# A graph layer and masked attention in one kernel: the value projection moved from the attention's outputs to the first layer

## What was changed

V = h2 Wv^T is made per chunk in the first layer. After tile 27 of chunk c, TensorE multiplies h2t of chunk c-1 with a two-part f16 copy of Wv^T (24 matmuls); ScalarE writes the f16 high part to `v_hi`, VectorE subtracts for `v_lo`, and does so between its last select and the thresholds of chunk c+1. The DMA stores of h2 go. Wv^T gets a power-of-two scale beside that of the score matrix, so the setup's operations cover two matrices. In the attention the sum over V is the output: VectorE multiplies it by the reciprocal row sum and adds x in one operation per 128 rows, at the first tile of the next chunk. ScalarE's evacuations and copies, and TensorE's transposes and projections, go. The freed PSUM bank becomes a third score bank (chunk 0 still uses two).

```diff
-ST_RING, X_RING, QK_RING = 8, 8, 2
+ST_RING, X_RING, QK_RING = 8, 8, 3
...
+    v_ps = mem.banks[:, 2:4, :].rearrange("p b (t d) -> p (b t) d", d=D)
+    last_v_ps = mem.banks[:, 0:2, :].rearrange("p b (t d) -> p (b t) d", d=D)
...
-        def store_values(c):
-            sp.wait_ge(h2_hi, c + 1)
-            sp.wait_ge(h2_lo, c + 1)
-            sp.dma_start(v_hi[:, bass.ds(c * TC, TC), 0:D], h2_st[:, 0, :, :]).then_inc(v_stored, 16)
-            sp.dma_start(v_lo[:, bass.ds(c * TC, TC), :], h2_st[:, 1, :, :]).then_inc(v_stored, 16)
...
+        def value_low(c, bank=v_ps):
+
+            dve.wait_ge(v_hi_done, c + 1)
+            nc.vector.scalar_tensor_tensor(v_lo[:, bass.ds(c * TC, TC), :], bank, 1.0 / H_SCALE,
+                                           v_hi[:, bass.ds(c * TC, TC), 0:D], ALU.mult, ALU.subtract)\
+                .then_inc(v_lo_done, 1)
...
+            if not first:
+                value_low(c - 1)
             if more:
                 thresholds(c + 1)
                 transpose_chunk(c + 1)
...
+            setup.then(nc.vector.tensor_single_scalar(scales[:, 2:3], scales[:, 0:1], H_SCALE, ALU.mult))
+            setup.then(nc.vector.reciprocal(exp_scale[:, :], scales[:, 2:3]))
+            nc.vector.tensor_scalar(wv_sp[:, :, 0, :], wv_f, scales[:, 1:2], None, ALU.mult)
+            setup.then(nc.vector.tensor_scalar(a_sp[:, :, 0, :], a_f, scales[:, 0:1], None, ALU.mult))
+            setup.then(nc.vector.scalar_tensor_tensor(wv_sp[:, :, 1, :], wv_f, scales[:, 1:2], wv_sp[:, :, 0, :],
+                                                      ALU.mult, ALU.subtract))
+            nc.vector.scalar_tensor_tensor(a_sp[:, :, 1, :], a_f, scales[:, 0:1], a_sp[:, :, 0, :],
                                            ALU.mult, ALU.subtract).then_inc(setup_done, 1)
...
+        def value_high(c, bank=v_ps):
+
+            act.wait_ge(v_done, c + 1)
+            nc.scalar.activation(v_hi[:, bass.ds(c * TC, TC), 0:D], bank, ACT.Copy, scale=1.0 / H_SCALE)\
+                .then_inc(v_hi_done, 1)
...
                 copy_h2t(c - 1)
+                value_high(c - 1)
             mlp_in(c)
...
-                pe.wait_ge(setup_done, 2)
+                pe.wait_ge(setup_done, 1)
+            else:
+                pe.wait_ge(v_lo_done, c)
...
+        def value_rows(c, bank=v_ps):
+
+            pe.wait_ge(h2_copied, DH * (c + 1))
+            pe.wait_ge(act_ready, HB * (c + 1))
+            for t in range(TC):
+                n = 0
+                for h in range(DH):
+                    for s, u in ((0, 0), (0, 1), (1, 0)):
+                        last = nc.tensor.matmul(bank[:, t, :], h2t[:, h, s, bass.ds(c * CH + t * P, P)],
+                                                wv_sp[:, h, u, :], start=(n == 0), stop=(n == 5))
+                        n += 1
+            last.then_inc(v_done, 1)
...
+                if k == V_AT:
+                    value_rows(c - 1)
             gather_rest(c)
             prep_chunk(c + 1)
             mlp(c)
...
-    qk_ps = [mem.banks[:, i, :] for i in (2, 3)]
-    m_ps = [mem.banks[:, i, :] for i in (6, 7)]
-    TAIL_PS = [m_ps[1], m_ps[0]] + qk_ps
+    qk_ps = [mem.banks[:, i, :] for i in (2, 3, 7)]
+    m_ps = mem.banks[:, 6, :]
...
+    def qk_bank(c, k):
+
+        return qk_ps[k % 2] if is0(c) else qk_ps[k % QK_RING]
+
+    def masked_before(c, k):
+
+        if is0(c):
+            return k - 1
+        return KT * c + (k - QK_RING + 1 if k >= QK_RING else k % QK_RING - 1 if k < 2 else -2)
 
...
-                last = nc.vector.tensor_single_scalar(r_sum[:, t, 0:1], pv_ps[t][:, D:D + 1], TINY, ALU.max)
+                last = nc.vector.tensor_scalar(r_sum[:, t, 0:1], pv_ps[t][:, D:D + 1], TINY, scales[:, 1:2],
+                                               ALU.max, ALU.mult)
             rs_seq.then(last)
-            nc.vector.reciprocal(r_sum[:, :, 1], r_sum[:, :, 0]).then_inc(rs_ready, 1)
+            rs_seq.then(nc.vector.reciprocal(r_sum[:, :, 1], r_sum[:, :, 0]))
             rs_seq.end()
 
-        def add_x2(c, t, bank=m_ps[1]):
-            dve.wait_ge(proj_done, TC * c + t + 1)
-            if t == 0:
-                dve.wait_ge(x2_loaded, 16 * (c + 1))
-                if not is0(c):
-                    dve.wait_ge(out_stored, 16 * c)
-            nc.vector.tensor_tensor(o_out[:, t, :], bank[:, D:2 * D], x2_in[:, t, :], ALU.add)\
-                .then_inc(out_ready, 1)
+        def outputs(c):
+            sums(c)
+            dve.wait_ge(x2_loaded, 16 * (c + 1))
+            if not is0(c):
+                dve.wait_ge(out_stored, 16 * c)
+            for t in range(TC):
+                nc.vector.scalar_tensor_tensor(o_out[:, t, :], pv_ps[t][:, 0:D], r_sum[:, t, 1:2], x2_in[:, t, :],
+                                               ALU.mult, ALU.add).then_inc(out_ready, 1)
...
-                    sums(c - 1)
+                    outputs(c - 1)
                 if more2 and k - 2 in T_AT:
                     split_t(c + 2, T_AT.index(k - 2))
-                proj_at = PROJ_AT if more else LAST_PROJ_AT
-                if not first and k - 1 in proj_at:
-                    add_x2(c - 1, proj_at.index(k - 1))
...
+            if k == 20:
+                value_low()
...
-        sums(NC - 1)
-        for t in range(TC):
-            add_x2(NC - 1, t, TAIL_PS[t])
+        outputs(NC - 1)
...
-        def evacuate(c):
-            act.wait_ge(rs_ready, c + 1)
-            if not is0(c):
-                act.wait_ge(o_tr, TC * c)
-            for t in range(TC):
-                nc.scalar.activation(o_n[:, t, :], pv_ps[t][:, 0:D], ACT.Copy, scale=r_sum[:, t, 1:2])\
-                    .then_inc(o_ready, 1)
-
-        def copy_ot(c, t, bank=m_ps[1]):
-            act.wait_ge(o_tr, TC * c + t + 1)
-            if bank is m_ps[1] and not (is0(c) and t == 0):
-                act.wait_ge(proj_done, TC * c + t)
-            nc.scalar.activation(o_t[:, t, :, :], bank[:, 0:D].rearrange("p (h q) -> p h q", h=DH), ACT.Copy)\
-                .then_inc(o_copied, 1)
-
...
+                if k == 0 and not is0(c):
+                    pe.wait_ge(out_ready, TC * (c - 1) + t + 1)
...
-        def transpose_o(c, t, bank=m_ps[1]):
-            pe.wait_ge(o_ready, TC * c + t + 1)
-            if bank is m_ps[1] and not (is0(c) and t == 0):
-                pe.wait_ge(out_ready, TC * c + t)
-            for h in range(DH):
-                last = nc.tensor.transpose(bank[:, h * P:(h + 1) * P], o_n[:, t, h * P:(h + 1) * P], ident[:, :])
-            last.then_inc(o_tr, 1)
-
-        def project(c, t, bank=m_ps[1]):
-            pe.wait_ge(o_copied, TC * c + t + 1)
-            for h in range(DH):
-                last = nc.tensor.matmul(bank[:, D:2 * D], o_t[:, t, h, :], wvt[:, h, :],
-                                        start=(h == 0), stop=(h == DH - 1))
-            last.then_inc(proj_done, 1)
-
...
+            if k == 18:
+                value_rows()
...
+        scores(1, 2)
+        values_there()
...
-        transpose_o(NC - 1, 0, TAIL_PS[0])
-        for t in range(TC):
-            if t + 1 < TC:
-                transpose_o(NC - 1, t + 1, TAIL_PS[t + 1])
-            project(NC - 1, t, TAIL_PS[t])
```

More of the change, by code:

```diff
@@ L44 @@
 TR_H2_AT = [20, 23]
+V_AT = 27
 EARLY = 2
@@ L125, in __init__ @@
         self.exp_scale = self.sb("exp_scale", [P, 1], F32)
-        self.wvt = self.sb("wvt", [P, DH, D], F32)
+        self.wv_sp = self.sb("wv_sp", [P, DH, 2, D], F16)
+        self.scales = self.sb("scales", [P, 4], F32)
         self.big = self.sb("big", [P, self.BIG], U8)
@@ L216, in layer0 @@
     wq_sb, wk_sb, wv_sb, a_f = (act_t[:, i, :].rearrange("p (h d) -> p h d", h=DH) for i in range(4))
+    wv_f = wq_sb
     b2_sb = hid_t[0:1, 0, 0:D]
     j_int = hid_t[:, 1, 0:KT].bitcast(I32)
-    a_abs = sb("a_abs", [P, 4], F32)
-    sc = sb("sc", [1, 4], F32)
+    w_max = scales[:, 0:2]
+    sc = sb("sc", [1, 6], F32)
     res_ps = mem.banks[:, 0:2, :]
@@ L229, in layer0 @@
     wvt_ps = mem.banks[:, 3, :].rearrange("p (h d) -> p h d", h=DH)
-    m_ps = mem.banks[:, 4, 0:P + 1]
+    m_ps = mem.banks[:, 4, 0:2 * P + 2]
+    v_ps = mem.banks[:, 2:4, :].rearrange("p b (t d) -> p (b t) d", d=D)
+    last_v_ps = mem.banks[:, 0:2, :].rearrange("p b (t d) -> p (b t) d", d=D)
     b2_ps = mem.banks[:, 5, 0:D]
@@ L253, in layer0 @@
     ln2_ready, h2_relu, h2_hi, h2_lo = sem("ln2_ready"), sem("h2_relu"), sem("h2_hi"), sem("h2_lo")
-    h2_tr, h2_copied, v_stored = sem("h2_tr"), sem("h2_copied"), sem("v_stored")
+    h2_tr, h2_copied = sem("h2_tr"), sem("h2_copied")
+    v_done, v_hi_done, v_lo_done = sem("v_done"), sem("v_hi_done"), sem("v_lo_done")
     def rows(t, c):
@@ L333, in chunk @@
             sp.dma_start(x_in[:, :, :], rows(x, c)).then_inc(xin_loaded, 16)
-            if not first:
-                store_values(c - 1)
             if more2:
@@ L603, in chunk @@
                 transpose_chunk(c + 1)
-        setup = Chain(dve, setup_chain, 7)
```

(111 more changed lines are left out.)

33 lines of the change are left out of this document (12 added, 21 removed).

## What the kernel has to compute

```python
h = maximum(layernorm(x), 0)
_, idx = top_k(adj, 16)                 # the first 16 neighbours of each row
hidden = h + h[idx].sum(1) / 16
x = x + relu(hidden @ W1 + b1) @ W2 + b2
h = maximum(layernorm(x), 0)            # h2 below
q, k, v = h @ Wq.T, h @ Wk.T, h @ Wv.T
scores = where(adj.T, q @ k.T, -1e30)
attn = where(adj.T, softmax(scores, 1), 0)
out = x + attn @ v
```

## The kernel as it stood

| | |
|---|---|
| time, median of 3 | 1297.33 us (1295.03 to 1298.73) |
| profiled execution, its span | 1294.8 us |
| TensorE busy | 1153.8 us (89%) |
| VectorE busy | 1181.1 us (91%) |
| ScalarE, GpSimd busy | 648.0 us (50%), 534.3 us (41%) |
| chain that ended last | TensorE 57%, VectorE 23%, issue 13% |
| VectorE, 128x1024 f32 from PSUM plus SBUF (L568) | 1,217 ns each |
| ScalarE, 128x1024 from PSUM to f16 (L699) | 1,024 ns each |
| TensorE f32 projection, 128x256 (L1319) | x128, 380 ns each from start to end |
| TensorE f32 transpose of the sum (L1313) | x64, 283 ns each from start to end |

### Its profile

How to read it: one execution, slowest core, us unless ns; L and a number is a source line. 1 busy time by engine, 2 the same in 40 slices (tenths; PEclk the granted TensorE clock), 3 DMA queues, 4 the chain that set the end, 5 groups by cost and what they waited for, 6 DMA issues and landing times.

```text
span 1294.8 us, 20924 instructions
## 1 busy us (share of the span) xinstructions
PE 1153.8 (89%) x6801; PEld 702.2 (54%) x6801; DVE 1181.1 (91%) x1701; ACT 648.0 (50%) x903; POOL 534.3 (41%) x419
## 2 busy tenths in 40 slices
PE   0668697987979899979999999999999999989988
PEld 0324253533535355436666666666666656656776
DVE  8998989999999973999999989989989989999894
ACT  5755452636355322225555555555555555455495
POOL 5424433527253320014444434434434434444386
PEclk9979898989989899999999999999999999999999
DMA  9965261634525020210000200100100100100101
GB/s 227 226 172 131 82 138 57 162 79 115 134 93 129 33 62 28 66 49 25 26 26 20 61 19 24 57 16 24 57 16 24 57 16 24 57 25 17 42 1 49
DMA packets 86366, 86.32 MB, mean 67 GB/s; under 512 B 3873, under 2 KB 78898, under 8 KB 86322
## 3 DMA queue, kind: packets, MB, share of 16 engines
q1 hardware_dynamic: 86322, 85.75, 25.3%
HBM read 68.96 MB, written 12.58 MB: 63 GB/s over the span
## 4 chain that ended last, share of the span: by engine, by line
PE 57%; DVE 23%; issue 13%; ACT 2%; DMA 2%; POOL 2%; DVEq 1%; SPq 0%; POOLq 0%; ACTq 0%
PE banks L1273 18%; PE banks L791 8%; PE banks L1285 7%; PE banks L1289 7%; PE banks L1287 7%; DVE small L558 6%; DVE small L1081 4%; DVE small L510 4%; PE banks L821 3%; PE banks L831 3%; PE banks L1319 2%; POOL small L1028 1%; DVE small L1107 1%; DMA adj_pair<-in_adj 1%; DVE adj_pair L1057 1%
## 5 line engine op out<-in xcount | busy, mean ns | idle before, releaser
L1028 POOL TENSOR_TENSOR small<-small 128x512 f16<-128x512 f32 x256 | 330.7, 1297 | 414.8 <-ACT small L1202 398.0
L1273 PE MATMUL banks<-small,h2t 128*128 128x512 f16 x1536 | 369.7, 380 | 19.9 <-DVE big L1069 17.8
L1196 ACT ACTIVATE small<-small,exp_bias,exp_scale 128x512 f32<-128x512 f32 x256 | 207.5, 811 | 266.8 <-DVE small L1107 266.8
L791 PE MATMUL banks<-small,big 128*128 128x512 f16 x1024 | 259.1, 409 | 64.0 <-DVE small L558 62.0
L1285 PE MATMUL banks<-v_hi,small 128*128 128x257 f16 x1024 | 280.7, 274 | 4.2 <-ACT rows_c L1210 3.6
L1289 PE MATMUL banks<-v_hi,small 128*128 128x257 f16 x1024 | 280.4, 274 | 0.0
L1287 PE MATMUL banks<-v_lo,small 128*128 128x256 f16 x1024 | 280.0, 273 | 0.0
L1081 DVE TENSOR_TENSOR small<-small,big 128x512 f32<-128x512 f32 x248 | 269.3, 1086 | 0.5
L1273 PEld LDWEIGHTS banks<-small,h2t 128*128 128x128 f16 x1536 | 147.9, 98 | 169.7 <-DVE big L1069 31.7
L1107 DVE TENSOR_TENSOR small<-big,small 128x512 f32<-128x512 f32 x256 | 230.3, 910 | 3.1 <-DVE small L1100 3.0
L558 DVE SCALAR_TENSOR_TENSOR small<-small,j_col,big 128x512 f16<-128x512 f32 x256 | 209.2, 877 | 16.5 <-ACT small L677 13.5
(11 more groups left out here) (126 smaller groups left out, 887.6 us busy)
## 6 DMA issues: line engine op xcount, KB each, us to landing
adj_pair<-in_adj SPq DMA_DIRECT2D x32, 512.0 KB, 3.5
big<-in_adj SPq DMA_DIRECT2D x32, 512.0 KB, 9.2
adj_pair<-in_adj SPq DMA_DIRECT2D x64, 256.0 KB, 2.7
h2t<-in_x SPq DMA_DIRECT2D x8, 512.0 KB, 10.0
h_scratch<-big SPq DMA_DIRECT2D x8, 512.0 KB, 7.3
small<-h_scratch SPq DMA_DIRECT2D x8, 512.0 KB, 11.8
rows_a<-in_x SPq DMA_DIRECT2D x8, 512.0 KB, 4.7
x_scratch<-rows_b SPq DMA_DIRECT2D x8, 512.0 KB, 3.2
```

Source lines behind the costliest of these rows:

```text
L791: last = nc.tensor.matmul(res_ps[:, h, :], h_j[:, k, s, h * P:(h + 1) * P], st[:, k % ST_RING, :], start=(k == 0 and s == 0), stop=False)
L1028: nc.gpsimd.tensor_tensor(p_lo[:, slot, :], p_32[:, slot, :], p_hi[:, slot, :], ALU.subtract)\
L1196: nc.scalar.activation(p_32[:, slot, :], p_32[:, slot, :], ACT.Exp, bias=exp_bias[:, :], scale=exp_scale[:, :])\
L1273: last = nc.tensor.matmul(qk_ps[k % QK_RING][:, :], h2t[:, h, s, k * P:(k + 1) * P], t_q[:, h, u, :], start=(n == 0), stop=(n == 5))
```

## Measured

The edit cost 2.0% of the run time.

The changed kernel took 1324.18 us (median; 1321.05 to 1324.90) against 1297.58 us before: ratio 1.0203, 95% interval 1.0187 to 1.0218, about 2% slower, with the interval on both sides of 2%. The profiled executions spanned 1321.7 us and 1294.8 us.

The account below looks back on a forecast made before the run. VectorE and TensorE were to set the pace by turns in the first layer, both full in the attention. First layer +41, attention and tail -17: +24, less a few us for slack, gave 1318 us, range 1302 to 1333.

Parts of the forecast that it names:

- The chain that was forecast: First layer: V's matmuls, ScalarE's copy and VectorE's subtraction delay the next selects by 5.7 us, in six chunks: +34 us.
- the slack that was there: First layer, before: VectorE done by 282.81, ahead of ScalarE's release of the next selects at 284.50.
- the chunk that the prediction read: First-layer chunk before the change: selects end at 275.21, tile 27 near 277.4, next selects released at 284.50.
- The last two values: End of the first layer: the last two chunks' values add about 5 us of TensorE.
- dropped a few us: Whole kernel: a few us taken off the sum of +24, as some of the delay may find slack.
- The second weight's setup: Setup for the first layer: about 2 us more of VectorE.
- the eight projections and eight transposes of a chunk: Attention: their removal saves TensorE 2.6 us per chunk, at 0.22 us a projection and half for a transpose.
- VectorE's pace would keep part of this gain: Attention: VectorE, busy 33.30 of 34.00 us, leaves 1.5 us gained in each of seven chunks: -11.
- The end: Last attention chunk, which lacks masks, gives 2 us, and the tail 4.

## Review

### Why the prediction held in its total, and where its terms were off

**The main cause: VectorE stood at a wait in front of work that did not need it.** The changed kernel is 26.6 us slower (1324.18 against 1297.58). VectorE's subtraction for `v_lo` waits for ScalarE's high part of V, 47.2 us in seven waits of up to 7.1, and in six of them the thresholds and transposes of the next chunk stand behind it. With only this subtraction put behind the thresholds and transposes, the kernel took 1294.76 us: 29.4 us came back, and a chunk of the first layer fell from 65.0 to 58.9 us. Nothing else was changed. That is about half of what the stretch up to the attention's first maxima (VectorE's reduction of the running maxima, once per attention chunk) had grown by (51.7 us in the profiled runs, of which 26.6 came back); the 25.1 that stay are near TensorE's own time for V, eight times 2.62 us, or 21.0. With 20 of the 24 matmuls of V left out and the wait left where it was, the kernel took 1304.06 us, 20.1 us less, near the 17.6 us that 20 matmuls of 0.11 us are in eight chunks. The attention and the end give back 24.8 us, about what V itself costs, so that the wait is left as the loss. As the Trainium skill has it (Perfetto Trace Analysis, "Tensor Engine Instruction (MATMUL, LD_WEIGHTS)"), the execution queues of VectorE, ScalarE and GpSimd are strictly first in, first out; this trace agrees: the thresholds start at 300.59 us, right behind the subtraction that was held until 299.44, and with the subtraction moved away they start as soon as the selects are done.

**The chain that was forecast is the one measured; its length was short by a third.** The prediction let the tile before V end 2.2 us behind the last select, added 2.6 us of matmuls, 1.1 of ScalarE and 1.3 of VectorE, took off the slack that was there, and came to 5.7 us per chunk (its addends as written give 5.6). Measured were 8.1. The matmuls (2.62) and the subtraction (1.22) were right. Off were:

- The turn from the last select to the next chunk's first: 16.5 us after, and 9.9 before on average, +6.6. VectorE goes on 1.5 us after TensorE's last matmul of V, not 1.1, and then the first select waits 0.65 us for the transposes, which was not in the sum. TensorE comes to V 3.0 us behind the last select, not 2.2; but that costs little, since the 2.2 was read in a chunk in which TensorE was early. In four of the six chunks before, it was as late as after, and there the slack was larger by as much (2.5 to 2.7 us instead of 1.7).
- The selects themselves: +1.5 us a chunk, put at nothing. The adjacency loads are waited for 8.5 us instead of 3.5 in total, 0.8 a chunk; what the rest is stays open.

**TensorE's granted clock moves this wait, but it is not what the change did.** In the chunk shown, 12 gather matmuls on the way to V took 5.04 us; the same ones took 3.71 in the chunk that the prediction read. In both TensorE had stood idle for 4.49 us, then made 4 matmuls and waited again for 0.95 and 0.64 us. The stretches after (first) and before (second); the columns are stretch, length, busy time of TensorE, its loads, VectorE, ScalarE and GpSimd, then the granted clock, DMA share and GB/s:

```profile
283.40:288.40 5.00, 4.91 (x13) 1.77 (x14) 5.00 (x9) 1.17 (x2) 0.08 (x1) 0.53 0.00 0
```

```profile
266.70:270.40 3.70, 3.67 (x15) 1.55 (x16) 3.70 (x6) 1.11 (x2) 0.02 (x1) 0.73 0.73 230
```

A mean of 0.53 is almost wholly the lower of its two levels (1.2 of 2.4 GHz); before, the clock rose sooner in the same stretch. But four other chunks before took 4.66 to 5.04 us for these matmuls, and the six after took 4.88 to 5.15. The kernel with two score banks, whose first layer is the changed kernel's, had both in one run. Two of its chunks, TensorE and then VectorE:

```profile
410.84 5.07 PE L809 MATMUL banks<-small,big 128*128 128x512 f16 x12 [0.99 <-DVE small L553]
...
475.41 3.52 PE L809 MATMUL banks<-small,big 128*128 128x512 f16 x12 [0.65 <-DVE small L553]
```

```profile
426.83 1.23 DVE L576 SCALAR_TENSOR_TENSOR v_lo<-banks,v_hi 128x1024 f32 x1 [7.09 <-ACT v_hi L715]
...
489.85 1.23 DVE L576 SCALAR_TENSOR_TENSOR v_lo<-banks,v_hi 128x1024 f32 x1 [5.88 <-ACT v_hi L715]
```

So 1.55 us of slower matmuls lengthen the wait by 1.2 us. Why the clock rises sooner in some chunks than in others is open.

**The smaller terms of the first layer.** The last two values were put at 5 us and cost 6.1: from VectorE's addition of the MLP result in the last chunk, of which the rows of before and after follow, to the first maxima it is 98.3 us before and 104.4 after.

```profile
469.48 1.23 DVE L568 TENSOR_TENSOR rows_b<-banks,rows_a 128x1024 f32<-128x1024 f32 x1 [6.15 <-PE banks L831]
```

```profile
515.04 1.22 DVE L563 TENSOR_TENSOR rows_b<-banks,rows_a 128x1024 f32<-128x1024 f32 x1 [5.39 <-PE banks L851]
```

From the last transposes to this addition the kernel gained 5.5 us (23.3 before, 17.7 after): so much of the six chunks' 48.6 us found slack, as the prediction had allowed when it dropped a few us. The second weight's setup was put at 2 us and cost 1.4 (the loop's first transposes start 2.5 us later, 1.1 of which the kernel was late before the setup). Its work was larger: 1.04 us of it fell into a wait of VectorE for GpSimd that stood there before.

**The gain in the attention was undercounted, because f32 matmuls were counted as single rows.** The prediction took the eight projections and eight transposes of a chunk as 2.6 us of TensorE. In the trace they are 4.35: a row of four f32 matmuls lasting 0.87 us is two calls, not four. An f16 matmul of 256 columns costs 0.11 us and an f32 one 0.43, four times as much. The Trainium skill (FP8 and Floating Point Precision, "TensorE Precision Notes") says that true FP32 takes four passes through the array; by that rule an estimate of 0.44 us comes out of the 0.11, and the trace agrees. Giving TensorE just this work back in a kernel with two score banks, with nobody waiting for its result, lengthened the six chunks that hold it by 25.9 us, all of the 26.1.

**The prediction said that VectorE's pace would keep part of this gain, 1.5 us per chunk being left. That step was too pessimistic.** It took VectorE's 33.30 busy us of 34.00 for work. But from the first to the last maxima VectorE's 850 operations kept it busy for 627.6 us before, and its 849 after for 611.4. Most of that is in its inversions of the mask, before and then after:

```profile
L1057 DVE TENSOR_SCALAR adj_pair<-adj_pair 128x512 uint32<-128x512 uint32 x56 | 43.3, 774 | 0.0
```

```profile
L1102 DVE TENSOR_SCALAR adj_pair<-adj_pair 128x512 uint32<-128x512 uint32 x56 | 29.0, 517 | 0.0
```

So part of the busy time before was not work; why these operations became shorter is open. The attention gained 19.1 us there (10.5 forecast). By the runs that is 25.9 us for TensorE's work and 3.0 for the third bank, less 9.8 us that are left over: with two banks and TensorE's work given back, that stretch took 668.5 us, against 658.6 before the change. One difference between these two kernels is that the outputs are no longer spread over four tiles but made at once, at a chunk's first tile. The second mask of a chunk, before and then after:

```profile
1037.43 0.69 DVE L1085 TENSOR_REDUCE max_col<-banks 128x4 f32<-128x512 f32 x1 [0.73 <-PE banks L1298]
...
1047.17 0.69 DVE L1069 SCALAR_TENSOR_TENSOR big<-adj_pair,banks 128x512 f32<-128x512 uint8 x1
```

```profile
1077.73 0.69 DVE L1130 TENSOR_REDUCE max_col<-banks 128x4 f32<-128x512 f32 x1 [0.22 <-PE banks L1319]
...
1087.93 1.66 DVE L1174 SCALAR_TENSOR_TENSOR rows_b<-banks,r_sum,rows_a 128x256 f32<-128x256 f32 x4 [0.23 <-DVE r_sum L1165]
1089.51 0.68 DVE L1114 SCALAR_TENSOR_TENSOR big<-adj_pair,banks 128x512 f32<-128x512 uint8 x1
```

It starts 9.7 us behind the maxima before and 11.8 after (11.8 also with two banks and TensorE's work given back), in the part of a chunk where TensorE waits for masks. TensorE's waits for masks were 2.4 us in a chunk before, and 4.4 with two banks and its work given back. That fits the 1.6 us per chunk, but no run has spread the outputs again, so this cause is argued and not shown; the kernels also differ in ScalarE's evacuations and copies.

**The end went as forecast.** 6 us were predicted for the last chunk and the tail. 5.7 were measured from the last maxima on, of which the tail gives 4.5: from the last reciprocal to the end of the span, 8.9 us before and 4.4 after. TensorE's dropped work in the last chunk did not count, since adding it there changed nothing (62.9 us to the end against 62.7). In the tail, evacuation, transposes, projections and additions no longer stand one behind the other. Timeline of VectorE, after:

```profile
1317.33 0.18 DVE L1165 RECIPROCAL r_sum<-r_sum 128x4 f32<-128x4 f32 x1
1317.55 1.66 DVE L1174 SCALAR_TENSOR_TENSOR rows_b<-banks,r_sum,rows_a 128x256 f32<-128x256 f32 x4
```

So the total was near (+20.7 forecast, +26.6 measured) partly by luck: an undercounted loss up to the first maxima (+41 forecast, +51.7 measured) met an undercounted gain in the attention.

### What to carry to other kernels

VectorE worked here strictly in the order in which it was told to, so an operation that waits for a long chain over other engines belongs behind the work that is ready without it. Here one such place cost 29 us of 1324, more than the whole change was able to gain in the attention. Before you price removed matmuls, count calls in the source against rows in the trace: f32 ones here had two rows each and cost four times an f16 one. Before you take a busy share for work, look whether the same operations last as long elsewhere. And read a turn between chunks in more than one chunk: here it lasted 8.8 to 10.3 us in one and the same run. A third buffer between two engines whose chains ran at 2.61 and 2.59 us per tile gave 3 us in 640.

### What the runs showed of the hardware

- After the same idle time of 4.49 us and the same 4 matmuls, 12 matmuls of 512 columns took from 3.52 to 5.07 us in the chunks of one run (the kernel with two score banks), at a mean granted clock of 0.77 and 0.52. In the kernel with VectorE's wait moved they took 3.70 to 5.14 us, so both occur with the wait in either place.
- VectorE's maximum of two SBUF operands lasts 0.68 us at the median, and 1.64 us when it meets GpSimd's subtraction, as here. The timeline of the changed kernel in the attention, VectorE and GpSimd:

```profile
1041.01 1.23 POOL L1073 TENSOR_TENSOR small<-small 128x512 f16<-128x512 f32 x1 [2.13 <-ACT small L1245]
1041.15 1.64 DVE L1126 TENSOR_TENSOR small<-small,big 128x512 f32<-128x512 f32 x1
```

GpSimd starts first and VectorE's maximum (L1126) ends 0.55 us after it, so most of its 1.64 us may be waiting and not its own work. The Trainium skill (SBUF — State Buffer, "SBUF: two separate sides") calls the port pair that the two engines share an exclusive lock for the whole instruction, taken by a VectorE operation with two SBUF inputs against a GpSimd one that reads SBUF. This pair of rows fits it within 0.13 us: held until 1042.24 and lasting 0.68 us from there, the maximum would end at 1042.92, and it ends at 1042.79. A VectorE that is busy for 33.30 of 34.00 us, as in the attention before, can therefore have some give: as many operations but one took it 16.2 us less from the first to the last maxima after the change.
